# A graph layer on one core: the last 6 of 49 node batches share their stretch with the first 12 of 49 edge groups

### Which function is being tuned?

```python
h = jnp.maximum(_layernorm(x, axis=-1), 0.0)
W = relu(edge_attr @ mlp_w1 + mlp_b1) @ mlp_w2 + mlp_b2      # 25000 x 128
messages = W * h[dst]
agg = segment_sum(messages, src, num_segments=100000)        # added up by src
out = x + (h + agg) @ lin_w + lin_b
```

### What was edited?

The node stage ends after 43 batches (`NBA`). The other six run beside edge groups 0 to 11 (`SHARED = 12`), half a batch beside each group, and the scatters of group j start two groups later. An early edge whose src lies in a batch that may not be stored yet gets `flag` 1: its scatter goes to a spare row, and later one-hot products (`select` times `xdst`) collect its row of y into one of four lists of 128 in SBUF (`lrow`), with its src carried beside it. At the end the four lists and the list of clashes are compared with each other, equal targets are summed, and five scatters add them in place of one. In the same change the src rows for the comparisons come by a broadcast DMA (`load_rows`) in place of TensorE's transposes, GpSimd normalises one tile of each quad (before: 1, 1, 1, 2), a batch is one contiguous piece of DRAM, the two fetches for the clash list stand 16 scatters before the last, PSUM banks are handed out by one fixed order for each reading engine, and all loops are written out.

The core of the diff:

```diff
+POOL_NORM = 1
+BANKS = 4
+SHARED = 12
+LISTS = 4
+CHUNKS = 3
+BN_AHEAD = 6
+EDGE_LAG = 2
+SELECT = 4
...
+def list_at(j):
+
+    m, chunk = divmod(j - SHARED - 3, CHUNKS)
+    return (m, chunk) if 0 <= m < LISTS else (None, None)
+
+
...
+            def load_rows(g):
+                if g >= 2:
+                    sp.wait_ge(clash_ready, g - 1)
+                else:
+                    sp.wait_ge(src_ready, 2)
+                window = src_win[g * QUAD * P:(g * QUAD + WINDOW + QUAD) * P, :].rearrange("a b -> b a")
+                sp.dma_start(rows[:, g % 2, :], window.to_broadcast([P, (WINDOW + QUAD) * P])
+                             ).then_inc(rows_loaded[g % 2], 16)
...
+            for j in range(NG):
+                b, h = NBA + j // 2, j % 2
+                if j < SHARED and h == 0 and b + AHEAD < NB:
+                    load(b + AHEAD)
+                if j + 2 < NG:
+                    load_attr(j + 2)
+                    load_rows(j + 2)
+                if j >= EDGE_LAG:
+                    store_y(j - EDGE_LAG)
+                if j < SHARED:
+                    store_half(b, h)
...
+            late = EDGE_LAG * 7
+            beside = ET - late
+
+            def scatter(t):
+                g, k = t // QUAD, t % QUAD
+                if t == 0:
+                    pool.wait_ge(dump_stored, 16)
+                    for b in range(NBA - XSLOTS, NBA):
+                        pool.wait_ge(out_stored[b % XSLOTS], out_count(b))
+                elif t % (2 * QUAD) == 0 and g <= SHARED:
+                    b = NBA + g // 2 - 1
+                    pool.wait_ge(out_stored[b % XSLOTS], out_count(b))
...
+            def fetch_list():
+                pool.wait_ge(lidx_ready, 1)
+                nc.gpsimd.indirect_dma_start(
+                    lsrc_i[:, :], None, src_win,
+                    bass.IndirectOffsetOnAxis(ap=lidx[:, 1:2], axis=0)).then_inc(lsrc_gathered, 16)
+                for s in range(QUADS):
+                    pool.wait_ge(y_stored[s], y_count(s))
+                nc.gpsimd.indirect_dma_start(
+                    frow[:, :], None, y_dram,
+                    bass.IndirectOffsetOnAxis(ap=lidx[:, 0:1], axis=0)).then_inc(frow_gathered, 16)
+
+            norm(0)
+            norm(1)
+            for n in range(QA):
+                norm(n + 2)
+                for t in range(n * beside // QA, (n + 1) * beside // QA):
+                    gather(t)
+            norm(QA + 2)
+            for j in range(SHARED):
+                q = QA + 2 * j
+                for h in range(2):
+                    if q + 3 + h < NQ:
+                        norm(q + 3 + h)
+                    if j < EDGE_LAG:
+                        for t in range(beside + late * (2 * j + h) // (2 * EDGE_LAG),
+                                       beside + late * (2 * j + h + 1) // (2 * EDGE_LAG)):
+                            gather(t)
+                    else:
+                        for k in range(2 * h, 2 * h + 2):
+                            scatter((j - EDGE_LAG) * QUAD + k)
+            for t in range((SHARED - EDGE_LAG) * QUAD, ET):
+                if t == ET - 4 * QUAD:
+                    fetch_list()
+                scatter(t)
             for k in range(QUAD):
                 pool.wait_ge(scattered[k], 16 * NG)
+            pool.wait_ge(t_ready, 1)
+            for m in range(TILES):
                 nc.gpsimd.indirect_dma_start(
+                    out, bass.IndirectOffsetOnAxis(ap=tidx[:, m:m + 1], axis=0),
+                    tsum[:, m, :], None, compute_op=ALU.add).then_inc(t_scattered if m else r_scattered, 16)
+            pool.wait_ge(t_scattered, 16 * LISTS)
...
+            def fill_list(m, chunk):
+                lo, hi = spans[m]
+                if chunk == 0:
+                    dve_free("m", m)
+                bank = dve_bank["m", m][1]
+                pe.wait_ge(carry_ready, 1)
+                for t in range(lo + (hi - lo) * chunk // CHUNKS, lo + (hi - lo) * (chunk + 1) // CHUNKS):
+                    slot = picked[0] % SELECT
+                    picked[0] += 1
+                    pe.wait_ge(select_ready, picked[0])
+                    nc.tensor.matmul(ps[:, bank, 0:D], select[:, slot, :], xdst[:, t, :],
+                                     start=(t == lo), stop=(t == hi - 1), skip_group_check=True)
+                    last = nc.tensor.matmul(ps[:, bank, D:D + 3], select[:, slot, :], carry[:, t, 0:3],
+                                            start=False, stop=(t == hi - 1), skip_group_check=True)
+                    last.then_inc(select_used, 1)
+                if chunk == CHUNKS - 1:
+                    pe.wait_ge(select_used, picked[0])
+                    pe.sem_inc(dve_filled, 1)
+
+            turn(0)
+            turn(1)
+            for n in range(QA):
+                node_step(n)
+            pe.wait_ge(e_loaded, E_PREP)
+            z(0)
+            turn_edges(0)
+            for j in range(NG):
+                q = QA + 2 * j
+                if j < SHARED:
+                    node_step(q)
+                if j + 1 < NG:
+                    z(j + 1)
+                    turn_edges(j + 1)
+                if j < SHARED:
+                    node_step(q + 1)
+                w(j)
+                if j:
+                    e_lin(j - 1)
+                if j == SHARED:
+                    ranks()
+                m, chunk = list_at(j)
+                if m is not None:
+                    fill_list(m, chunk)
+            e_lin(NG - 1)
...
+            def compare(g, k):
+                t = g * QUAD + k
+                if k == 0:
+                    dve.wait_ge(rows_loaded[g % 2], 16 * (g // 2 + 1))
+                ins = nc.vector.scalar_tensor_tensor(
+                    out=eqs[:, k, :], in0=rows[:, g % 2, k * P:(k + IN_FLIGHT) * P], scalar=src_f[:, t:t + 1],
+                    in1=before[:, (TILES - IN_FLIGHT) * P:], op0=ALU.is_equal, op1=ALU.mult,
+                    accum_out=clash[:, t:t + 1])
+                if k == QUAD - 1:
+                    ins.then_inc(clash_ready, 1)
...
+            def early_flags():
+                nc.vector.tensor_tensor(flag[:, :], src_f[:, 0:EARLY], thr[:, :], ALU.is_ge).then_inc(src_ready, 1)
+                dve.wait_ge(src_ready, 4)
+                nc.vector.tensor_tensor(moved[:, :], flag[:, :], off[:, 0:EARLY], ALU.mult).then_inc(src_ready, 1)
+
+            def goals():
+                dve.wait_ge(src_ready, 5)
+                nc.vector.tensor_copy(goal[:, EARLY:], src_f[:, EARLY:])
+                nc.vector.tensor_tensor(goal[:, 0:EARLY], src_f[:, 0:EARLY], moved[:, :], ALU.add)
+                nc.vector.tensor_tensor(off[:, 0:EARLY], off[:, 0:EARLY], moved[:, :], ALU.subtract).then_inc(src_ready, 1)
...
+            def beside_nodes(slot):
...
+                elif 6 <= slot < 6 + 2 * BN_AHEAD:
+                    for t in range(2 * (slot - 6), 2 * (slot - 6) + 2):
+                        e_bn(t)
+                elif slot == 18:
+                    dve.wait_ge(e_stats, QUADS)
+                    for step in first_edges[0:3]:
+                        step()
+                elif slot == 19:
+                    compare(0, 0)
+                    compare(0, 1)
...
+                elif slot == 23:
+                    dve.wait_ge(src_ready, 6)
+                    put_off(0)
+                    target(0)
...
+            def carries():
+                for s in range(XSLOTS):
+                    dve.wait_ge(out_stored[s], out_count(max(c for c in range(NB) if c % XSLOTS == s)))
...
+            chosen = [0]
+
+            def selects(m, chunk):
+                lo, hi = spans[m]
+                n = hi - lo
+                if chunk == 0:
+                    nc.vector.tensor_scalar(part[:, 0, 0:n], place[:, lo:hi], float(m * P), None, ALU.is_ge)
+                    link(nc.vector.tensor_scalar(placel[:, 0:n], place[:, lo:hi], float(m * P), None, ALU.subtract))
+                    link(nc.vector.scalar_tensor_tensor(out=part[:, 1, 0:n], in0=placel[:, 0:n], scalar=float(P),
+                                                        in1=part[:, 0, 0:n], op0=ALU.is_lt, op1=ALU.mult))
+                    link(nc.vector.tensor_tensor(listed[:, lo:hi], listed[:, lo:hi], part[:, 1, 0:n], ALU.add))
+                for t in range(lo + n * chunk // CHUNKS, lo + n * (chunk + 1) // CHUNKS):
+                    slot = chosen[0] % SELECT
+                    chosen[0] += 1
+                    if chosen[0] > SELECT:
+                        dve.wait_ge(select_used, chosen[0] - SELECT)
+                    nc.vector.tensor_scalar(select[:, slot, :], slot_row[:, :], placel[:, t - lo:t - lo + 1], None,
+                                            ALU.is_equal).then_inc(select_ready, 1)
+
+            def keep_list(m):
+                dve.wait_ge(dve_filled, d_place("m", m) + 1)
+                nc.vector.tensor_copy(lrow[:, m, 0:131], ps[:, dve_bank["m", m][1], 0:131]).then_inc(dve_emptied, 1)
+
```

(231 more changed lines are left out.)

1019 lines of the change are left out of this document (439 added, 580 removed).

### What did one profiled run look like?

One profiled execution on the slowest core, in us unless ns is written; L12 is line 12 of the kernel. 1 busy time (PEld: TensorE's weight loads), 2 busy tenths in 40 slices (PEclk: granted clock), 3 DMA queues, 4 the chain that ended last, 5 costly groups with the idle time before them and its releaser, 6 DMA issues.

```text
span 749.2 us, 14408 instructions
## 1 busy us (share of the span) xinstructions
PE 557.1 (74%) x3649; PEld 416.3 (56%) x3649; DVE 562.0 (75%) x2566; ACT 480.9 (64%) x1154; POOL 612.1 (82%) x651
## 2 busy tenths in 40 slices
PE   2999999999999999999999999999998100000000
PEld 2878888888888887888555665556665100000000
DVE  7899999999999999999899999999999100000001
ACT  4799999999999999998677777777776000000000
POOL 4788888888888888888388888888888888888883
PEclk9999999999999999999999999999999555555555
DMA  8599999999999998995466766676667444444431
GB/s 319 196 338 347 328 346 330 339 341 346 331 342 339 339 346 326 351 341 200 130 117 122 121 114 113 114 122 120 116 113 124 36 35 36 36 35 36 35 36 14
DMA packets 79306, 147.39 MB, mean 197 GB/s; under 512 B 9623, under 2 KB 60492, under 8 KB 66990
## 3 DMA queue, kind: packets, MB, share of 16 engines
q1 hardware_dynamic: 44574, 121.26, 46.0%
q0 software_dynamic: 34704, 25.85, 24.6%
HBM read 69.67 MB, written 77.40 MB: 196 GB/s over the span
## 4 chain that ended last, share of the span: by engine, by line
PE 50%; DVE 18%; POOL 17%; issue 10%; DMA 2%; DVEq 1%; ACT 1%; SPq 0%; POOLq 0%
PE ps L453 24%; POOL out_dram L390 16%; PE ps L438 15%; DVE eqs L888 8%; PE ps L444 7%; DVE stat L871 3%; PE ps L525 1%; PE ps L509 1%; DVE xs L914 1%; PE ps L466 1%; DMA out_dram<-xdst,sidx 1%; DVE stat L796 1%; ACT hne L642 1%; PE ps L518 1%; DVEq L871 1%
## 5 line engine op out<-in xcount | busy, mean ns | idle before, releaser
L390 POOL DMA_INDIRECT out_dram<-xdst,sidx x196 | 305.7, 1560 | 70.0 <-issue 52.4
L604 ACT ACTIVATE hn<-xs,chain 128x128 f32<-128x128 f32 x539 | 231.8, 486 | 1.2 <-DVE chain L783 1.2
L355 POOL DMA_INDIRECT xdst<-x_dram,dst_i x196 | 191.2, 975 | 33.1 <-issue 33.1
L453 PE MATMUL ps<-lw_sb,hT 128*128 128x128 f32 x1568 | 213.5, 280 | 0.0
L453 PEld LDWEIGHTS ps<-lw_sb,hT 128*128 128x128 f32 x1568 | 192.3, 193 | 4.2 <-issue 1.2
L796 DVE BATCH_NORM_STATS2 stat<-xs 128x6 f32<-128x128 f32 x784 | 177.8, 274 | 1.6 <-DMA xs<-x_dram 1.6
L791 DVE TENSOR_TENSOR xs<-ps,xs 128x512 f32<-128x512 f32 x196 | 134.2, 685 | 12.2 <-PE ps L444 4.5
L438 PE MATMUL ps<-ident,hn 128*128 128x128 f32 x784 | 128.0, 287 | 13.7 <-POOL hn L349 12.7
L349 POOL TENSOR_SCALAR hn<-xs,chain 128x128 f32<-128x128 f32 x245 | 109.7, 451 | 20.3 <-DVE chain L783 12.8
L438 PEld LDWEIGHTS ps<-ident,hn 128*128 128x128 f32 x784 | 86.3, 143 | 63.1 <-issue 53.4
L888 DVE SCALAR_TENSOR_TENSOR eqs<-ps,srcg,before 128x384 bf16<-128x384 f32 x196 | 116.9, 608 | 0.0
(11 more groups left out here) (103 smaller groups left out, 510.5 us busy)
## 6 DMA issues: line engine op xcount, KB each, us to landing
xs<-x_dram SPq DMA_DIRECT2D x48, 1024.0 KB, 7.2
out_dram<-xs SPq DMA_DIRECT2D x48, 1024.0 KB, 5.2
y_dram<-xdst SPq DMA_DIRECT2D x49, 256.0 KB, 2.5
xs<-attr_t_dram SPq DMA_DIRECT2D x49, 100.0 KB
xdst<-x_dram,dst_i POOLq DMA_INDIRECT x196
out_dram<-xdst,sidx POOLq DMA_INDIRECT x196, 3.3
xs<-x_dram SPq DMA_DIRECT2D x2, 512.0 KB, 4.1
out_dram<-xs SPq DMA_DIRECT2D x4, 256.0 KB
```

Source lines behind the costliest of these rows:

```text
L355: nc.gpsimd.indirect_dma_start(xdst[:, t, :], None, x, bass.IndirectOffsetOnAxis(ap=dst_i[:, t:t + 1], axis=0)).then_inc(gathered_early if ...
L390: nc.gpsimd.indirect_dma_start(out, bass.IndirectOffsetOnAxis(ap=sidx[:, t:t + 1], axis=0), xdst[:, t, :], None, compute_op=ALU.add).then_ ...
L453: last = nc.tensor.matmul(ps[:, QUADS + q, k * P:(k + 1) * P], hT[:, q, k * P:(k + 1) * P], lw_sb[:, :], start=(q % 2 == 0 and k == 0), st ...
L604: last = nc.scalar.activation(hn[:, q, k, :], xs[:, s, t, :], ACT.Identity, bias=chain[:, s, 7, t:t + 1], scale=chain[:, s, 6, t:t + 1])
```

### How fast was the old version?

| | before |
|---|---|
| median of 3 runs (lowest to highest) | 752.32 us (751.13 to 752.82) |
| the profiled execution: its own time, span of the profile | 750.95 us, 749.2 us |
| busy share of the span: TensorE, VectorE, ScalarE, GpSimd | 74%, 75%, 64%, 82% |
| 196 scatters on GpSimd, busy | 305.7 us, mean 1560 ns |
| 196 gathers on GpSimd, busy | 191.2 us, mean 975 ns |
| 245 normalised tiles on GpSimd (5 a batch), busy | 109.7 us, mean 451 ns |
| 539 normalised tiles on ScalarE (11 a batch), busy | 231.8 us, mean 486 ns |
| 4 comparisons a group on VectorE, mean | 608 ns |
| edge messages on VectorE between 368 and 560 us | 43 |

### What happened to the run time?

Change in run time: +2.2%.

| | before | after |
|---|---|---|
| median (lowest to highest) | 752.45 us (751.13 to 752.82, 4 runs) | 768.44 us (766.88 to 770.07, 4 runs) |
| span of the profile | 749.2 us | 768.2 us |
| ratio to before, 95% interval | | 1.0224 (1.0200 to 1.0248) |

The kernel became slower by 16.0 us. The forecast was 755 us, slightly slower, with 736 to 778 as its range.

What follows compares the result with a forecast made beforehand. Node batches were taken as bound by TensorE, VectorE and DMA together, the edge stage by GpSimd. 18 us won against 10 and 5 lost gave about 749 us; 6 us of contention made 755, 8 in 10 between 736 and 778.

Steps and rivals of the forecast that it cites:

- the first scatter starts at 350 us, 18 us earlier: Start of the edge stage: batch 43 opens its adds at 333 us, two groups of lag follow; 350 instead of 368.
- The first 40 scatters run at 2.1 us, plus 0.5 us a group for contention: Scatters beside node batches: 2.1 instead of 1.86 us each, 10 us lost; stretched landings add 6 us.
- The other 156 keep their pace.: Scatters after the shared stretch: no time lost, at the old step of 1.864 us.
- A window takes an estimated 1.0 us of the DMA engines.: Shared stretch: one broadcast window of 393 KB, estimated from the node stage's rate, within about 8.0 of 8.5 us a group.
- The end costs 5 us net.: After the edge groups: four more scatters 7.4 us, about 3 us of vector chain saved, list fetches 2.6 us kept.
- The strongest way to the other side: Edge stage: SBUF comparisons, no row transposes, no traffic collision, first scatter near 340, end at 739 us; faster 0.37.
- the 6 us of contention: Shared groups: added traffic stretches landings under three in flight and holds up normalisations, 0.5 us a group.

### Why the prediction had the direction and missed the size

The forecast was 755 us; the kernel took 768.4 us (752.45 before). The main cause of the slowdown is the replacement of TensorE's transposes of src by a broadcast DMA of 384 KB, a window of src values, for each edge group. With all but the first two of those windows taken away (and each edge sent to a row of its own, in the control too) the kernel took 755.7 instead of 768.9 us: 13.2 us. Added to the kernel before, where nothing read them, the same windows took it from 751.1 to 771.3 us. They load the DMA engines (share from 0.68 to 0.95 between 450 and 550 us), the scatters land later (4.9 instead of 3.6 us there), and with at most three in flight GpSimd waits: 24.0 us of such waits in all instead of 4.0.

The other part of the replacement costs as well: comparisons with both inputs in SBUF lengthen the scatters beside them. One such comparison more per tile cost the kernel before 6.8 us more than the same one reading PSUM (763.4 and 756.6 us). After the change the 196 scatters themselves are busy for 315.5 us instead of 305.7; that this is the comparisons' doing is shown in the kernel before, and no run put them back on PSUM in the kernel after.

Point by point:

- **Node batches keep their pace, the first scatter starts at 350 us, 18 us earlier.** Right: 348.2 us, 19.6 earlier.
- **The first 40 scatters run at 2.1 us, plus 0.5 us a group for contention: 16 us lost.** Right in size: 2.31 us, 17.9 us lost. The two terms hold apart from each other too. In the pair in which each edge has a row of its own, these 40 steps lost 16.6 us with windows and 9.8 without: the sum had 10 for GpSimd's work and 6 for the traffic. The DMA engines were busy 0.82 of this stretch (350 to 438 us), where the sum had about 8.0 of 8.5 us; landings were waited for already at that load.
- **"The other 156 keep their pace."** This step failed. They ran at 1.977 us instead of 1.864, and 14.9 us were lost here (17.5, less 2.6 us for the two fetches of the clash list, which the sum had in its end). Two costs stand where the sum had nothing. The scatters themselves lasted 7.8 us longer in all (249.5 us instead of 241.7): the comparisons' move to SBUF. And the gaps between them grew by about 7.1 us: the sum put the new traffic only into the 12 shared groups, at 0.5 us a group, while a window comes with all 49. Taking the windows away in the pair gave 5.8 us back in this stretch. The DMA share of 0.67 in the edge stage before seemed to leave room, but room in the mean doesn't protect a chain with three in flight: in that pair, between 450 and 550 us, the share was 0.70 with windows and 0.56 without, the scatters landed after 4.3 and 3.3 us, and the step was 2.06 and 1.93 us.
- **A window takes an estimated 1.0 us of the DMA engines.** A little low: 23 windows added between 450 and 550 us to the kernel before raised the share by 0.27, about 1.2 us each.
- **The end costs 5 us net.** Nearly right: 3.4 us from the last scatter to the end, and the fetches' 2.6 us earlier.
- **The strongest way to the other side: comparisons from SBUF help, TensorE is rid of its transposes, and the first scatter starts near 340 us.** None of that gain came. The comparison took 609 ns instead of 608. TensorE wasn't the bound of the edge stage: before the change its work there was done at 592 us, and the scatters went on to 731. The move from PSUM to SBUF, put down as a gain, was a cost to another engine.

The measured sum is -19.6 (start), +17.9 (first 40), +17.5 (the rest), +3.4 (end), which makes, but for rounding, the 19 us between the two profiled executions; the predicted one was -18, +16, 0 and +5. The direction was put at only 0.52 and hung on the 6 us of contention; it came out by that term and by two costs that the sum did not have. The sharing, the idea of the change, pays: with 2 batches beside 4 groups in place of 6 beside 12 the kernel took 775.6 us, 7.2 more. No cost of the one-hot products was seen: with 23 in place of 98, and the early edges of the tiles left out missing from the output, it took 768.5 us (764.5 to 771.3).

What stays open: how much of a window's cost goes by its bytes. Cut from 384 to 256 KB, with a copy on VectorE in return, the kernel took 767.1 us, 1.4 less. The two prices, 13.2 and about 6.8 us, come from different kernels and needn't add up in this one; by them the change with both taken back would take an estimated 748.4 us (768.4 - 13.2 - 6.8), a little faster than before, but this was not run. Nor was any run made with more scatters in flight, or with the smaller parts of the change (GpSimd's share of the normalisations, the layout of a batch, the order of the PSUM banks, the written-out loops) taken back one by one.

### What carries over to other kernels?

Price added traffic over every stretch where it runs, not only over the one that the change is about, and ask which chain there depends on landings: a queue with few transfers in flight feels a load before the DMA engines are full (here at a share of 0.70). When an operand moves from PSUM to SBUF, look beside the engine that reads it at GpSimd: the reader's own time may stay the same while GpSimd's instructions grow. And judge a change with several parts part by part: here the main idea gained, and a replacement made beside it lost more.

### What did the hardware show beyond what was expected?

- A comparison on VectorE with both inputs in SBUF made GpSimd's scatters longer. With one input in PSUM, an added 128x384 comparison left the scatters at a mean of 1.560 us; with both in SBUF the mean was 1.601 us and some took up to 1.92 us. The Trainium skill, "SBUF — State Buffer", section "Who interferes with whom", says that a VectorE instruction with two SBUF inputs contends with a GpSimd instruction that reads SBUF; the pair of runs, 763.4 and 756.6 us, agrees. The same section infers for `tensor_tensor` with both inputs in SBUF that it doesn't hold up GpSimd's making of descriptors; no run here has a `tensor_tensor` in that place, but beside a `scalar_tensor_tensor` the instruction that issues the scatter did last longer. Whether it is the scatter's reading of its indices from SBUF that waits was not tried.
- Transfers on SyncE's queue delay those on GpSimd's. While SyncE's queue was busy 56.6% of the sixteen engines' time instead of 28.8% (450 to 550 us, windows added to the kernel before), GpSimd's scatters landed after 4.9 us instead of 3.6. The Trainium skill, "DMA: Bandwidth & Descriptors", section "Queues, rings and completion order", says that each DMA engine goes round the queues that have work, packet by packet; the longer landings agree with it.
